# Score products on the 32 array rows of their own head

## What was changed

The K tile loses its copies: one tile of 128 rows holds the four heads at partitions 32j and on, as Q does. Both score products are issued on the 26 rows of their head, which puts them on one of four tiles of 32 rows x 128 columns. The heads of the products for the maximum are taken in the order 2, 3, 0, 1 instead of 0, 1, 2, 3, and VectorE writes the maxima accordingly. The expert stage's two tail tiles, which had lain in K's space, get space of their own.

```diff
--- before.py
+++ after.py
@@ -190,7 +190,7 @@
 
         Q = [sb(f"Q{i}", [P, N], F32R) for i in range(2)]
 
-        K = [sb(f"K{i}", [P, GH, N], F32R) for i in range(2)]
+        K = [sb(f"K{i}", [P, N], F32R) for i in range(2)]
         V = [sb(f"V{i}", [P, NT, GH, 32]) for i in range(2)]
         beta_g = [sb(f"beta_g{i}", [P, GH]) for i in range(2)]
         probs = sb("probs", [P, 8, HALF])
@@ -213,7 +213,7 @@
         mid = x_space[:, 3 * N:4 * N].rearrange("p (i n) -> p i n", i=2)
 
 
-        tail_hi, tail_lo = (K[0][:, 2 * i:2 * i + 2, :].rearrange("p a (b n) -> p (a b) n", n=HALF) for i in range(2))
+        tail_hi, tail_lo = (sb(f"tail{i}", [P, TAIL, HALF], F32R) for i in range(2))
         tail_mid = probs[:, 0:TAIL, :]
         TAIL_UP, TAIL_DOWN = (0, 1, 5, 2), (6, 7)
 
@@ -237,6 +237,14 @@
         def a_bank(s, kind):
 
             return (0, 1, 5)[A_BANK[s]] if kind == "attention" else s % 2
+
+        def head_rows(j):
+
+            return slice(32 * j, 32 * j + ROWS)
+
+        def max_head(a_i):
+
+            return (a_i + 2) % GH
 
         def tiles(i):
             return ps[:, i, :].rearrange("p (t c) -> p t c", c=P)
@@ -299,7 +307,7 @@
                 for j in range(GH):
                     head = it * GH + j
                     sp.dma_start(Q[p][32 * j:32 * j + ROWS, :].bitcast(F32), q_dram[head]).then_inc(sig("qk_loaded"), 16)
-                    sp.dma_start(K[p][32 * j:32 * j + ROWS, j, :].bitcast(F32), k_dram[head]).then_inc(sig("qk_loaded"), 16)
+                    sp.dma_start(K[p][32 * j:32 * j + ROWS, :].bitcast(F32), k_dram[head]).then_inc(sig("qk_loaded"), 16)
 
             def load_expert(e, u):
                 sp.dma_start(w_raw[u][:, 0:DM], a["L0_ffn_W1"][e]).then_inc(sig(f"w_loaded{u}"), 16)
@@ -481,8 +489,8 @@
 
             def score_max(a_i, to, p):
 
-                nt, mh, j = a_i // 8, a_i // 4 % 2, a_i % 4
-                mm(bank(to), Q[p][:, P * nt:P * (nt + 1)], K[p][:, j, HALF * mh:HALF * (mh + 1)],
+                nt, mh, rows = a_i // 8, a_i // 4 % 2, head_rows(max_head(a_i))
+                mm(bank(to), Q[p][rows, P * nt:P * (nt + 1)], K[p][rows, HALF * mh:HALF * (mh + 1)],
                    start=True, stop=True).then_inc(sig("max_scores"), 1)
 
             def move_max(count, n):
@@ -544,7 +552,7 @@
                         pe.wait_ge(sig("max_moved"), it * 2 + 2)
                     if s == TURN[1] + 4 and not final:
                         pe.wait_ge(sig("max_moved"), it * 2 + 3)
-                    mm(bank(b_bank(s)), K[p][:, j, P * mt:P * (mt + 1)], Q[p][:, HALF * half:HALF * (half + 1)],
+                    mm(bank(b_bank(s)), K[p][head_rows(j), P * mt:P * (mt + 1)], Q[p][head_rows(j), HALF * half:HALF * (half + 1)],
                        start=True, stop=True).then_inc(sig("scores"), 1)
                     if kind == "ffn":
                         u = ffn_unit(g, s)
@@ -844,7 +852,7 @@
             red = nc.vector.tensor_reduce
 
             def take_max(a_i, at, count):
-                nt, mh, j = a_i // 8, a_i // 4 % 2, a_i % 4
+                nt, mh, j = a_i // 8, a_i // 4 % 2, max_head(a_i)
                 dve.wait_ge(sig("max_scores"), count + 1)
                 red(mxp[:, nt, mh, j:j + 1], bank(at), X, ALU.max).then_inc(sig("maxed"), 1)
 
@@ -1247,7 +1255,7 @@
             nc.gpsimd.affine_select(out=ident[:, :], in_=ident[:, :], compare_op=ALU.not_equal, fill=1.0,
                                     base=0, pattern=[[-1, P]], channel_multiplier=1).then_inc(sig("ident"), 1)
             for i in range(2):
-                nc.gpsimd.memset(K[i][:, :, :].bitcast(F32), 0.0).then_inc(sig("qk_zero"), 1)
+                nc.gpsimd.memset(K[i][:, :].bitcast(F32), 0.0).then_inc(sig("qk_zero"), 1)
                 nc.gpsimd.memset(Q[i][:, :].bitcast(F32), 0.0).then_inc(sig("qk_zero"), 1)
                 nc.gpsimd.memset(V[i][:, :, :, :], 1.0).then_inc(sig("v_ones"), 1)
             pool.wait_ge(sig("v_ones"), 2)
```

## What the kernel has to compute

```python
h = _layernorm(x) * (1 + ca) + sa
qkv = (h @ Wqkv).reshape(B, N, 3, H, HD).transpose(2, 0, 3, 1, 4)       # H = 16, HD = 8, N = 1024
attn = einsum('bhnd,bhmd->bhnm', q, k) * (SCALE / TEMPERATURE)
attn = attn * alpha[None, :, None, None] + beta[None, :, None, None]
attn = softmax(attn, axis=-1) * gamma[None, :, None, None]
out = einsum('bhnm,bhmd->bhnd', attn, v * (1.0 + ka))
x = x + ga * (out @ Wproj + bproj)
h = _layernorm(x) * (1 + cb) + sb
mid = relu(einsum('nd,edh->neh', t, W1) + b1)                            # t = h @ W_in + b_in, 8 experts, 512 wide
eout = einsum('neh,ehd->ned', mid, W2) + b2
x = x + gb * (einsum('ne,ned->nd', route, eout) @ W_out + b_out)
```

## Baseline

| what | value |
|---|---|
| median of 3 runs | 1444.21 us (1442.89 to 1445.38) |
| profiled execution, span | 1441.4 us |
| TensorE matmul busy | 1314.6 us, 91% |
| TensorE weight load busy | 760.8 us, 53% |
| VectorE busy | 959.7 us, 67% |
| ScalarE busy | 941.2 us, 65% |
| GpSimd busy | 495.9 us, 34% |
| chain that ended last | PE 48%, issue 23%, POOL 12%, DVE 10% |
| maxima, line 849 | 1024, 685 ns each, 669.5 us busy |
| exponentials, line 743 | 1024, 601 ns each, 571.6 us busy |
| score products, line 485 | 1024, 459 ns each, 463.5 us busy |
| score products, line 547 | 1024, 404 ns each, 412.2 us busy |

### One profiled run, no edit

The page is one execution under the profiler, slowest core; times in us unless marked ns, Lnnn a source line. Parts: engine busy times, 40 slices in busy tenths (PEclk is TensorE's granted clock), DMA queues, the critical chain, the costliest instruction groups (busy, mean ns, idle before and its releaser), DMA issues.

```text
span 1441.4 us, 22742 instructions
## 1 busy us (share of the span) xinstructions
PE 1314.6 (91%) x6122; PEld 760.8 (53%) x6122; DVE 959.7 (67%) x1864; ACT 941.2 (65%) x1646; POOL 495.9 (34%) x644
## 2 busy tenths in 40 slices
PE   3679999998899999998899999998999999965997
PEld 2435444443456665664456665664456665533775
DVE  8478887888765666667766666668766666214786
ACT  2324666665567777774567777775577777852875
POOL 3011000000045565650055565650055655640222
PEclk8757999999899999999999999999999999995999
DMA  5821101102031210202031210203031211111222
GB/s 149 269 103 40 30 3 29 29 3 60 3 86 33 71 32 30 72 18 76 3 86 33 71 35 27 72 18 75 16 72 33 70 47 33 47 50 43 75 73 73
DMA packets 59083, 78.84 MB, mean 55 GB/s; under 512 B 8836, under 2 KB 41400, under 8 KB 58968
## 3 DMA queue, kind: packets, MB, share of 16 engines
q1 hardware_dynamic: 58968, 77.50, 19.1%
HBM read 58.46 MB, written 18.49 MB: 53 GB/s over the span
## 4 chain that ended last, share of the span: by engine, by line
PE 48%; issue 23%; POOL 12%; DVE 10%; DMA 3%; ACT 2%; SPq 1%; POOLq 0%; DVEq 0%; ACTq 0%
PE ps L485 13%; PE ps L527 11%; PE ps L547 10%; POOL mid_lo L1218 6%; DVE mxp L849 5%; POOL accT L1202 3%; PE ps L495 3%; PE ps L497 3%; PE ps L496 3%; POOL qk_lo L249 1%; SPq L407 1%; POOL qk_hi L248 1%; DMA k_dram<-qk_lo 1%; PE ps L614 1%; PE ps L645 1%
## 5 line engine op out<-in xcount | busy, mean ns | idle before, releaser
L849 DVE TENSOR_REDUCE mxp<-ps 128x1 f32<-128x512 f32 x1024 | 669.5, 685 | 294.0 <-PE ps L485 288.2
L743 ACT ACTIVATE probs<-ps 128x512 f32<-128x512 f32 x1024 | 571.6, 601 | 333.3 <-PE ps L547 330.4
L485 PE MATMUL ps<-K,Q 128*128 128x512 f32 x1024 | 463.5, 459 | 33.4 <-DVE mxp L849 27.6
L547 PE MATMUL ps<-Q,K 128*128 128x512 f32 x1024 | 412.2, 404 | 2.6 <-ACT probs L743 2.6
L485 PEld LDWEIGHTS ps<-K,Q 128*128 128x128 f32 x1024 | 199.4, 195 | 329.1 <-DVE mxp L849 233.3
L1218 POOL TENSOR_TENSOR mid_lo<-x_all,mid_hi 128x512 fp32r<-128x512 f32 x192 | 247.6, 1290 | 285.1 <-ACT x_all L734 282.9
L527 PE MATMUL ps<-probs,V 128*32 128x512 f32 x2048 | 278.5, 620 | 3.0 <-DVE oT L885 1.8
L547 PEld LDWEIGHTS ps<-Q,K 128*128 128x128 f32 x1024 | 196.4, 192 | 48.6 <-ACT probs L743 17.7
L734 ACT ACTIVATE mid_hi<-ps,b1T 128x512 fp32r<-128x512 f32 x192 | 132.3, 689 | 15.7 <-PE ps L497 0.3
L734 ACT ACTIVATE x_all<-ps,b1T 128x512 f32<-128x512 f32 x192 | 131.0, 682 | 0.0
L1202 POOL TENSOR_TENSOR accT<-accT,x_all 128x512 f32<-128x512 f32 x64 | 86.1, 1345 | 103.0 <-DVE x_all L879 103.0
(11 more groups left out here) (191 smaller groups left out, 1025.3 us busy)
## 6 DMA issues: line engine op xcount, KB each, us to landing
w_raw<-in_L_ffn_W SPq DMA_DIRECT2D x68, 256.0 KB, 3.2
x_all<-route_dram SPq DMA_DIRECT2D x33, 512.0 KB, 4.6
Q<-q_dram SPq DMA_DIRECT2D x64, 104.0 KB
K<-k_dram SPq DMA_DIRECT2D x64, 104.0 KB
q_dram<-qk_hi SPq DMA_DIRECT2D x8, 512.0 KB, 4.7
k_dram<-qk_hi SPq DMA_DIRECT2D x8, 512.0 KB, 6.0
o_dram<-oT SPq DMA_DIRECT2D x128, 18.0 KB
x_all<-in_L_attn_x SPq DMA_DIRECT2D x4, 512.0 KB, 6.7
```

Source lines behind the costliest of these rows:

```text
L485: mm(bank(to), Q[p][:, P * nt:P * (nt + 1)], K[p][:, j, HALF * mh:HALF * (mh + 1)], start=True, stop=True).then_inc(sig("max_scores"), 1)
L547: mm(bank(b_bank(s)), K[p][:, j, P * mt:P * (mt + 1)], Q[p][:, HALF * half:HALF * (half + 1)], start=True, stop=True).then_inc(sig("scores ...
L743: act_fn(probs[:, s % 8, :], bank(b_bank(s)), ACT.Exp).then_inc(sig("exps"), 1)
L849: red(mxp[:, nt, mh, j:j + 1], bank(at), X, ALU.max).then_inc(sig("maxed"), 1)
```

## Forecast, written ahead of the run

TensorE set the pace in attention before, VectorE was to after. Gains of 25 us in attention, 10 us beside the mixing work and 0 beside the experts gave 1444 - 35, about 1409 us; range 1370 to 1460 in 8 of 10 cases.

## On the chip

Change in run time: +9.3%.

The changed kernel takes 1575.96 us (median of 4 runs, 1571.05 to 1581.14) against 1443.55 us before (4 runs, 1440.94 to 1445.38): ratio 1.0925, 95% interval 1.0891 to 1.0959. It is slower by about 132 us, and the spans of the two profiles differ by 130.6 us (1572.0 against 1441.4).

The account below looks back on a forecast made before the run.

Parts of the forecast that it names:

- The pairs overlap: All score stages: neighbouring products on different 32-row groups run side by side, up to 0.9 us off a four-step attention block.
- VectorE was to set the pace in attention: Four attention groups: VectorE replaces TensorE as limit, 256 steps at about 0.8 us lose some 12 per cent, 25 us.
- The post groups were to gain 10 us: Mixing work between attention and experts: 192 steps give 0.05 us each, 10 us.
- The expert stage was counted as even: 576 expert steps: about 14 added shape changes per 12 steps against overlap savings, between nothing and 30 us gained, counted 0.
- The rival named in the prediction: Expert stage: pairs start apart behind a drain, costing 67 us, ending at about 1476 us; slower overall had chance 0.22.

## Looking back

### Why the prediction was wrong

**The main cause.** The forecast was 1409 us, 35 us less than before; the kernel took 1575.96 us, 132 us more. The main cause is TensorE's clock, which the score products on 26 of the array's 128 rows, overlapped and so soon over, no longer kept up: in the four attention groups the granted clock was 0.51 instead of 1.00 and their time rose from 202.4 to 273.9 us; in the three post groups it was 0.59 to 0.65 instead of 0.91 to 0.94 and they took 39.4 us more. At the start of the attention groups the clock was at its lower level in both kernels, and only before the change did it rise; ahead of the second post group it stood at 1.00 (700 to 740 us) and was lost in the group itself, so the low start is not the whole reason. Adding four products of all rows to a block, with everything else of the change in place, brought the attention groups' clock to 0.96 and their time to 223.4 us. Issuing the pairs on 64 rows instead of 26 brought it to 0.98 and 193.4 us.

**The pairs overlap, as forecast.** The prediction said that products on different row groups run side by side. They do, and even four at a time: starts at 299.71, 299.71, 299.72 and 299.72 us. The Trainium skill says the same in "TensorE: Matmul & The Clock Gate", section "Why this matters for your kernels": small products sliced at different groups of 32 rows run concurrently, with starts at most 4 ns apart. The trace agrees as far as its hundredths of a microsecond can show: its four starts lie within 0.01 us.

**VectorE was to set the pace in attention, 25 us gained: this step failed.** The sum took every duration from rows at full clock and carried them over to a kernel that uses the array differently. At the half clock the value block, which the change leaves alone, takes 1.93 us instead of 1.07 in each of 64 blocks, some 55 us in all, and with it TensorE sets the pace again: VectorE stood idle 93.4 us before its maxima in these groups, against 29.0 us before the change.

The size was too large at full clock as well, as far as the run with pairs on 64 rows shows: with the clock at 0.98 the four groups gained 9.0 us (202.4 to 193.4), not 25. The sum let nearly all of VectorE's wait for products go, 25 of the 29.0 us. The row of VectorE's maxima in the four groups, before the change, after it, and with pairs on 64 rows (busy us, mean ns, idle before):

```profile
L849 DVE TENSOR_REDUCE mxp<-ps 128x1 f32<-128x512 f32 x246 | 153.7, 682 | 29.0 <-PE ps L485 26.5 <-issue 2.6
...
L857 DVE TENSOR_REDUCE mxp<-ps 128x1 f32<-128x512 f32 x246 | 154.5, 683 | 93.4 <-PE ps L493 91.0 <-issue 2.4
...
L851 DVE TENSOR_REDUCE mxp<-ps 128x1 f32<-128x512 f32 x246 | 154.1, 683 | 20.6 <-PE ps L486 18.2 <-issue 2.4
```

On 64 rows 20.6 of the 29.0 us of waiting were left. VectorE still waited behind each value block for the first score product: 0.57 us at 291.22 and 0.29 us at 294.00 in that run, against 0.57 us at 302.53 before the change. What 26 rows would give at full clock no run shows.

**The post groups were to gain 10 us and lost 39.4**, for the same reason. When the score products were left on all rows in attention and post groups, a post group took 76 to 82 us, against 76 to 80 before the change. The gain of 10 us did not come on 64 rows either: post groups of 77.6, 81.8 and 79.3 us at clocks of 0.80 to 0.85.

**The expert stage was counted as even, and lost 22.6 us.** The prediction set 14 added shape changes in 12 steps against overlapping pairs, with a balance between nothing and 30 us gained. The first three expert groups took 246.9 instead of 244.3 us, the second three 251.7 instead of 244.4, and all that follows, with the last entry's experts without scores in it, 12.7 us more. With row groups beside the experts alone the first three groups took 242.2 us, at a clock of 0.99. The Trainium skill, in "TensorEngine Tiling (Array Packing)", section "Key Properties", says that changing the tiling mode drains TensorE. The changed kernel's timeline beside the experts shows what that costs on each side:

```profile
620.00 0.50 PE L503 MATMUL ps<-mid_hi,qk_hi 128*128 128x512 f32 x1
...
620.57 0.39 PE L505 MATMUL ps<-mid_lo,qk_hi 128*128 128x512 f32 x1
...
620.88 0.18 PEld L493 LDWEIGHTS ps<-K,Q 26*128 26x128 f32 x1 [0.36 <-DVE mxp L857]
620.89 0.50 PE L493 MATMUL ps<-K,Q 26*128 26x512 f32 x1
...
620.89 0.50 PE L555 MATMUL ps<-Q,K 26*128 26x512 f32 x1
...
621.32 0.50 PE L503 MATMUL ps<-t_hi,qk_hi 128*128 128x512 f32 x1
```

From the last expert product to the pair are 0.32 us and from the pair to the next expert product 0.43, where undisturbed starts are 0.23 us apart; the next product's 0.50 us holds 0.11 us of exposed weight load. From one first expert product to the next (620.00 to 621.32) 1.32 us pass. Before the change the same five products took 1.17 us, one behind the other. So a pair costs 0.40 us for its two changes of shape, 0.2 us each as the sum had it, and saves 0.23: alone between expert products it loses. Two pairs together gain, for they take the same 0.43 us (622.21 to 622.65).

Over the whole kernel the balance was a loss even with the clock kept up elsewhere: with row groups beside the experts only, the kernel took 1459.99 us against 1441.0, ratio 1.0126, interval 1.0053 to 1.0198. How much of it is the shape changes and how much the clock, which was 0.99 in the first three expert groups of that run and 0.96 in the next, is not shown.

**The rival named in the prediction** was a pair that does not start together behind a drain, with 1476 us. It did not come about: pairs start together behind a change of shape too (620.89 and 620.89). Most of the loss has a reason that the prediction did not name at all.

**What the first explanation missed.** Short busy time was the first theory. With all products on one row group they ran one after another, TensorE was busy 347.9 of 350.3 us, and the clock stayed at 0.51; the kernel took 1887.99 us. The Trainium skill, in "TensorE: Matmul & The Clock Gate", section "What's actually happening", ties the clock to how busy the array has lately been. The runs agree only if busy is not read as the profile's busy share: at 99% on 26 rows the clock was 0.51, at 84% on 64 rows 0.98. Rows are not all of it: with all 128 rows but 128 instead of 512 columns for each score product, the clock of the attention groups was 0.65 on average, and they took 220.5 us.

**What stays open.** Which share of the 132 us is the clock and which the change's own gains and losses cannot be read from one run, since no kernel had the changed order, nothing added, and the full clock throughout. For the attention stage the run with four more products bounds it: with work added and none taken away 50.5 of the 71.5 us came back, so at least that much is the clock. That the clock is the cause of the post groups' loss rests on their clock in the windows and on the two runs that issued their products on 64 or all rows; no products were added there.

### What to carry to other kernels

Before putting short contractions on row groups, look at the granted clock of the stage and ask what keeps it up: here the attention groups had the full clock while the score products ran over the zero rows of the K copies too, which compute nothing, and the value products gained from it as well (1.07 us a block instead of 1.93). A sum of durations from a profile holds only at the clock at which they were measured, so give a change that makes TensorE do less a branch with the durations at half clock. Where a stage stays packed with products of all 128 rows, as beside the experts, row groups did less to the clock (0.92 to 0.96 instead of 0.93 to 1.00), but each change of shape cost 0.2 us, two for a pair that saves 0.23.

### What the hardware showed that was not expected

| attention groups | PE busy share | clock | us |
|---|---|---|---|
| before, 128 rows, one after another | 97% (195.8 of 202.4) | 1.00 | 202.4 |
| changed, 26 rows, overlapped | 90% (247.5 of 273.9) | 0.51 | 273.9 |
| 26 rows, all on one row group | 99% (347.9 of 350.3) | 0.51 | 350.3 |
| 64 rows, overlapped in pairs | 84% (161.9 of 193.4) | 0.98 | 193.4 |
| 128 rows, a quarter of the columns | 93% (204.7 of 220.5) | 0.65 | 220.5 |
| changed, two products of 128 rows added | 97% (253.9 of 263.1) | 0.68 | 263.1 |
| changed, four added | 96% (214.6 of 223.4) | 0.96 | 223.4 |

The profile's busy share does not tell which clock a stage gets, for it counts a product on 26 rows like one on 128, and at half clock each product lasts longer. One behind the other, score products on 128 rows had the full clock and on 26 rows half of it, though K's copy holds only zeros in the other 102 rows. And the same instructions can run at either level within one execution: with two products added, the first attention group took 45.0 us and the next 71.2 us, where the kernel before had 44.7 and 51.7 us at full clock in both.
